# Experts' low parts on two engines, and a batch-norm chain of which part is done ahead and part behind

### What does this kernel compute?

```python
def _L0_gnn_ref(x, adj, router_w, router_b, expert_w, bn_gamma, bn_beta):
    top1 = jnp.argmax(x.mean(axis=1) @ router_w + router_b, axis=-1)
    W = expert_w[top1]
    support = jnp.einsum('bnh,bhk->bnk', x, W)
    out = jnp.einsum('bnm,bmk->bnk', adj, support)
    s = jax.ops.segment_sum(out.sum(axis=1), top1, num_segments=n_exp)
    ss = jax.ops.segment_sum((out * out).sum(axis=1), top1, num_segments=n_exp)
    cnt = ...                       # graphs of each expert, times 256 nodes
    mean = s / cnt
    var = ss / cnt - mean * mean
    inv = jax.lax.rsqrt(var[top1][:, None, :] + BN_EPS)
    y = (out - mean[top1][:, None, :]) * inv * bn_gamma[top1][:, None, :] + bn_beta[top1][:, None, :]
    return jax.nn.relu(y)

h = jnp.maximum(_layernorm(x, axis=-1), 0.0)
x = x + _L0_gnn_ref(h, adj, ...)
h = jnp.maximum(_layernorm(x, axis=-1), 0.0)
x = x + _L1_gnn_ref(h, adj, adj, ...)      # attention, 16 heads of 32
```

### Which lines change?

At the start, VectorE makes the even-numbered low blocks of the experts and GpSimd the odd-numbered ones. GpSimd makes two of its eight between the layer norms of the first two graphs and six behind the second, ahead of its splits of the first adjacencies; each engine counts its blocks with a semaphore of its own.

Between the phases, VectorE forms the graph sums of the first 31 graphs before it takes the statistics of the last, and those of the last graph alone behind them. It spreads scale and shift for graphs 0 and 1 only before the end of phase one, and for the other 30 at the beginning of phase two; what this needs is kept in the tile of the moments (`kept`). GpSimd waits for that at the beginning of its frames. Scale and shift are applied to graph 0 by GpSimd for two of its four blocks and by ScalarE for the other two.

```diff
@@ start, GpSimd @@
+                def expert_low(e):
+                    for k in range(KT * e + 1, KT * (e + 1), 2):
+                        pool.wait_ge(expert_hi_ready, k + 1)
+                        pool.tensor_tensor(expert_lo[:, k], raw_w[:, k], expert_hi[:, k].bitcast(F32),
+                                           ALU.subtract).then_inc(expert_lo_pool, 1)
+
                 normaliser(0, 0)
+                expert_low(0)
                 normaliser(0, 1)
+                for e in range(1, E):
+                    expert_low(e)
                 split_adj(0, 0)
                 split_adj(0, 1)
@@ start, VectorE @@
                 def expert_low(e):
-                    for k in range(KT * e, KT * (e + 1)):
+                    for k in range(KT * e, KT * (e + 1), 2):
                         dve.wait_ge(expert_hi_ready, k + 1)
                         dve.tensor_tensor(expert_lo[:, k], raw_w[:, k], expert_hi[:, k].bitcast(F32),
-                                          ALU.subtract).then_inc(expert_lo_ready, 1)
+                                          ALU.subtract).then_inc(expert_lo_dve, 1)
@@ start, TensorE (SyncE waits in the same way) @@
-                pe.wait_ge(expert_lo_ready, KT * E)
+                pe.wait_ge(expert_lo_dve, KT * E // 2)
+                pe.wait_ge(expert_lo_pool, KT * E // 2)
@@ shared by both phases @@
+        kept = out_moments[:].rearrange("p b k s -> p (b k s)")
+        kept_onehot = kept[:, 480:480 + E * B].rearrange("p (e b) -> p e b", e=E)
+        eab = kept[:, 480 + E * B:480 + E * B + 2 * E * KT].rearrange("p (s e k) -> p s e k", s=2, e=E)
+
+        def apply_bn_to(dve, bs, then):
+            count = bs.stop - bs.start
+            pv = kept[:, 0:E * KT * count].rearrange("p (b k e) -> p b k e", b=count, k=KT)
+            for s in range(2):
+                then(dve.tensor_tensor(pv, kept_onehot[:, :, bs].rearrange("p e b -> p b e").unsqueeze(2).to_broadcast([P, count, KT, E]),
+                                       eab[:, s].rearrange("p e k -> p k e").unsqueeze(1).to_broadcast([P, count, KT, E]), ALU.mult))
+                then(dve.tensor_reduce(bn_apply[:, s, bs], pv, AX_X, ALU.add))
@@ end of phase one, VectorE @@
                         if not more:
                             count_graphs()
+                            graph_sums(slice(0, B - 1), B - 1)
+                            return
+                def graph_sums(bs, ready):
+                    dve.wait_ge(out_moments_ready, ready)
+                    m = out_moments[:, bs].rearrange("p b k s -> p s k b")
...
+                def last_graph():
+                    dve.wait_ge(out_t_ready, B)
+                    for k in range(KT):
+                        op = dve.bn_stats(out_moments[:, B - 1, k], out_t[:, 1, k])
+                    op.then_inc(out_moments_ready, 1)
+                    graph_sums(slice(B - 1, B), B)
+                    expert_sums()
...
+                    dve.tensor_scalar(evar, evar, BN_EPS, None, ALU.add).then_inc(bn_var_ready, 1)
+                    then(dve.tensor_copy(kept_onehot, onehot))
+                    dve.wait_ge(bn_inv_step, 1)
...
+                    apply_bn_to(dve, slice(0, 2), then)
-                for s in range(2):
-                    pv = pick.rearrange("p e k b -> p (e k b)").rearrange("p (b k e) -> p b k e", b=B, k=KT)
...
-                    then(dve.tensor_reduce(bn_apply[:, s], pv, AX_X, ALU.add))
@@ start of phase two @@
-            for k in range(KT):
+            for k in range(HALF if isinstance(i, int) and b == 0 else KT):
                 op = pool.tensor_scalar(y[:, k], y[:, k], scale_shift[:, 0, k:k + 1], scale_shift[:, 1, k:k + 1],
                                         ALU.mult, ALU.add)
...
         apply_bn(0, 0)
         double_adj(0, 0)
+        pool.wait_ge(bn_rest_step, 4)
...
+        act.wait_ge(scale_shift_ready, 1)
+        act.wait_ge(landed[0], 32)
+        for k in range(HALF, KT):
+            act.activation(y[:, k], y[:, k], ACT.Identity, bias=scale_shift[:, 1, k:k + 1],
+                           scale=scale_shift[:, 0, k:k + 1]).then_inc(first_y_ready, 1)
...
+        apply_bn_to(dve, slice(2, B), then)
         frames(dve, steps_of(DVE_AT, DVE_ADD, DVE_ZERO), near, far)
...
+                if isinstance(i, int) and b == 0:
+                    pe.wait_ge(first_y_ready, HALF)
                 pe.wait_ge(y_ready, b + 1)
```

More of the change, by code:

```diff
@@ L99, in build @@
         expert_hi_ready = sem("expert_hi_ready")
-        expert_lo_ready = sem("expert_lo_ready")
+        expert_lo_dve = sem("expert_lo_dve")
+        expert_lo_pool = sem("expert_lo_pool")
         pads_ready = sem("pads_ready")
@@ L198, in build @@
             einv = tmp(E, KT)
-            eab = tmp(2, E, KT)
             etmp = tmp(E, KT)
@@ L229, in _ @@
                 load_x(1, 0)
-                sp.wait_ge(expert_lo_ready, KT * E)
+                sp.wait_ge(expert_lo_dve, KT * E // 2)
+                sp.wait_ge(expert_lo_pool, KT * E // 2)
                 def pair(i, last):
@@ L477, in pair @@
                         op.then_inc(out_moments_ready, 1)
+                def graph_sums(bs, ready):
+                    dve.wait_ge(out_moments_ready, ready)
+                    m = out_moments[:, bs].rearrange("p b k s -> p s k b")
+                    half = float(N // 2)
+                    dve.tensor_tensor(gtmp[:, 0, :, bs], m[:, 1], m[:, 1], ALU.mult)
+                    dve.tensor_tensor(gtmp[:, 1, :, bs], m[:, 4], m[:, 4], ALU.mult)
+                    then(dve.tensor_tensor(gsum[:, 0, :, bs], m[:, 1], m[:, 4], ALU.add))
+                    then(dve.tensor_tensor(gtmp[:, 0, :, bs], gtmp[:, 0, :, bs], gtmp[:, 1, :, bs], ALU.add))
+                    then(dve.tensor_tensor(gsum[:, 1, :, bs], m[:, 2], m[:, 5], ALU.add))
+                    dve.tensor_scalar(gsum[:, 0, :, bs], gsum[:, 0, :, bs], half, None, ALU.mult)
+                    then(dve.scalar_tensor_tensor(out=gsum[:, 1, :, bs], in0=gtmp[:, 0, :, bs], scalar=half, in1=gsum[:, 1, :, bs],
+                                                  op0=ALU.mult, op1=ALU.add))
@@ new lines, in expert_sums @@
+                def expert_sums():
+                    mask = onehot.unsqueeze(2).to_broadcast([P, E, KT, B])
+                    for s in range(2):
+                        then(dve.tensor_tensor(pick, gsum[:, s].unsqueeze(1).to_broadcast([P, E, KT, B]), mask, ALU.mult))
+                        then(dve.tensor_reduce(esum[:, s], pick, AX_X, ALU.add))
+                def last_graph():
[5 more added lines that the diff above has]
+                    expert_sums()
+                    for s in range(2):
+                        then(dve.tensor_tensor(emean[:, s], esum[:, s], ecount.unsqueeze(2).to_broadcast([P, E, KT]), ALU.mult))
+                    then(dve.tensor_tensor(etmp, emean[:, 0], emean[:, 0], ALU.mult))
+                    then(dve.tensor_tensor(evar, emean[:, 1], etmp, ALU.subtract))
+                    dve.tensor_scalar(evar, evar, BN_EPS, None, ALU.add).then_inc(bn_var_ready, 1)
+                    then(dve.tensor_copy(kept_onehot, onehot))
+                    dve.wait_ge(bn_inv_step, 1)
+                    then(dve.tensor_tensor(eab[:, 0], einv, bn_gb[:, 0], ALU.mult))
+                    then(dve.tensor_tensor(etmp, emean[:, 0], eab[:, 0], ALU.mult))
+                    then(dve.tensor_tensor(eab[:, 1], bn_gb[:, 1], etmp, ALU.subtract))
+                    apply_bn_to(dve, slice(0, 2), then)
@@ L482, in _ @@
                 pair(PAIRS - 1, True)
[L485 to L496, removed]
-                for s in range(2):
-                    then(dve.tensor_tensor(pick, gsum[:, s].unsqueeze(1).to_broadcast([P, E, KT, B]), mask, ALU.mult))
-                    then(dve.tensor_reduce(esum[:, s], pick, AX_X, ALU.add))
@@ L500, in _ @@
[L500 to L506, removed]
@@ L507, in _ @@
-                then(dve.tensor_tensor(etmp, emean[:, 0], eab[:, 0], ALU.mult))
-                then(dve.tensor_tensor(eab[:, 1], bn_gb[:, 1], etmp, ALU.subtract))
-                for s in range(2):
-                    pv = pick.rearrange("p e k b -> p (e k b)").rearrange("p (b k e) -> p b k e", b=B, k=KT)
-                    then(dve.tensor_tensor(pv, onehot.rearrange("p e b -> p b e").unsqueeze(2).to_broadcast([P, B, KT, E]),
-                                           eab[:, s].rearrange("p e k -> p k e").unsqueeze(1).to_broadcast([P, B, KT, E]), ALU.mult))
-                    then(dve.tensor_reduce(bn_apply[:, s], pv, AX_X, ALU.add))
+                last_graph()
@@ L604, in build @@
         phase_two(nc, ctx, hinted, wait_alone, wait_past, x_rows, adj_rows, scratch, out_rows, attn_hi, attn_lo, ident, ident16,
-                  neg_half, bn_apply, h[:, 0], h[:, 1], out_t[:, 0], out_t[:, 1], graph_landed)
+                  neg_half, bn_apply, apply_bn_to, h[:, 0], h[:, 1], out_t[:, 0], out_t[:, 1], graph_landed)
 FRAME = 100 * H
@@ L636, in phase_two @@
```

(10 more changed lines are left out.)

### What does the profiler show before the change?

One profiled execution on the slowest core, in us unless ns is written; L12 is line 12 of the kernel. 1 busy time (PEld: TensorE's weight loads), 2 busy tenths in 40 slices (PEclk: granted clock), 3 DMA queues, 4 the chain that ended last, 5 costly groups with the idle time before them and its releaser, 6 DMA issues.

```text
span 1617.6 us, 53791 instructions
## 1 busy us (share of the span) xinstructions
PE 1493.6 (92%) x16642; PEld 1273.2 (79%) x16642; DVE 1327.6 (82%) x4209; ACT 1252.3 (77%) x3633; POOL 1089.8 (67%) x1323
## 2 busy tenths in 40 slices
PE   3999999984899999999999999999999999999985
PEld 3888888874787888888888888888888888888874
DVE  5555555554898999999999999999999999999984
ACT  4555555531888899988999988899888999888974
POOL 3433334423777887787778888887777788888864
PEclk9999999996999999999999999999999999999997
DMA  5444444321787877777777777777777787767766
GB/s 182 143 143 143 136 139 137 134 90 65 138 157 151 163 158 161 163 157 166 170 169 168 160 151 156 163 157 164 159 160 165 174 167 164 161 149 161 163 107 118
DMA packets 599202, 243.98 MB, mean 151 GB/s; under 512 B 545906, under 2 KB 562290, under 8 KB 599154
## 3 DMA queue, kind: packets, MB, share of 16 engines
q1 hardware_dynamic: 599154, 243.38, 66.6%
HBM read 75.52 MB, written 33.55 MB: 67 GB/s over the span
## 4 chain that ended last, share of the span: by engine, by line
PE 32%; DVE 14%; ACT 9%; issue 8%; DMA 3%; SPq 3%; POOL 2%; DVEq 1%; ACTq 0%; POOLq 0%
PE ps_g L1110 16%; PE ps_g L1126 11%; ACT prob L917 5%; DMA pt<-prob 3%; DVE a L1006 3%; ACT prob L925 3%; SPq L775 2%; DVE nonzero L1014 2%; PE ps_s L1140 2%; POOL prob L848 2%; DVE partials L970 2%; DVE x L963 2%; DVE result L1040 1%; PE ps_o L1159 1%; ACT ot_raw L904 1%
## 5 line engine op out<-in xcount | busy, mean ns | idle before, releaser
L848 POOL TENSOR_TENSOR prob<-prob 128x512 f16<-128x512 f32 x512 | 593.1, 1171 | 199.5 <-ACT prob L925 186.4
L917 ACT ACTIVATE prob<-a,least 128x256 f32<-128x256 f32 x1024 | 509.6, 500 | 29.5 <-DVE least L1006 16.9
L1006 DVE CUSTOM_DVE_ANT_0 a<-ps_s,bias 128x256 f32<-128x256 f32 x1024 | 375.7, 418 | 19.9 <-DVE nonzero L1014 7.0
L1110 PE MATMUL ps_g<-h2t,attn_hi 128*128 128x256 f32 x2048 | 339.9, 289 | 6.7 <-DVE h2t L980 3.3
L1014 DVE TENSOR_REDUCE nonzero<-a 128x2 f32<-128x512 f32 x512 | 338.9, 678 | 2.6 <-issue 2.6
L925 ACT ACTIVATE prob<-prob 128x512 f16<-128x512 f32 x512 | 315.5, 622 | 16.5 <-DMA pt<-prob 7.4
L1110 PEld LDWEIGHTS ps_g<-h2t,attn_hi 128*128 128x128 f32 x2048 | 284.5, 191 | 16.2 <-DVE h2t L980 10.2
L1159 PE MATMUL ps_o<-pt,v 128*32 128x256 f16 x6144 | 189.1, 276 | 57.8 <-DMA pt<-prob 57.8
L1159 PEld LDWEIGHTS ps_o<-pt,v 128*32 128x32 bf16 x6144 | 158.6, 98 | 78.6 <-issue 66.5
L1110 PE MATMUL ps_g<-h2t,attn_lo 128*128 128x256 f32 x1024 | 207.5, 285 | 0.0
L917 ACT ACTIVATION_READ_ACCUMULATOR prob<-a,least 128x1 f32 x1024 | 193.6, 189 | 1.5 <-issue 1.5
(11 more groups left out here) (108 smaller groups left out, 2636.5 us busy)
## 6 DMA issues: line engine op xcount, KB each, us to landing
x_in<-in_x SPq DMA_DIRECT2D x32, 512.0 KB, 4.3
out_t_scratch<-out_t SPq DMA_DIRECT2D x32, 512.0 KB, 3.0
h<-in_x SPq DMA_DIRECT2D x32, 512.0 KB, 5.4
out_t<-out_t_scratch SPq DMA_DIRECT2D x32, 512.0 KB, 4.2
out<-result SPq DMA_DIRECT2D x64, 256.0 KB, 2.3
adj_t_in<-in_adj_t SPq DMA_DIRECT2D x32, 256.0 KB, 3.2
adj_in<-in_adj SPq DMA_DIRECT2D x32, 256.0 KB, 5.5
pt<-prob SPq DMA_TRANSPOSE x512, 3.3
```

Source lines behind the costliest of these rows:

```text
L848: pool.tensor_tensor(prob16[:, h % 4, 1], prob[:, h % PROBS], prob16[:, h % 4, 0], ALU.subtract).then_inc(p_lo_ready, 1)
L917: op = act.activation(prob[:, h % PROBS, t], a[:, h % AS, t], ACT.Exp, bias=least[:, h % AS, t:t + 1], scale=-1.0, accum_out=row_sum[:, u, ...
L1006: op = dve.tensor_tensor_reduce(a[:, h % AS, t], ps_s[:, h % QUAD, t], bias[:, u, t], -1.0, BIG, ALU.add, ALU.min, least[:, h % AS, t:t + 1])
L1110: op = pe.matmul(ps_g[:, QK_BANK[t], w * N:(w + 1) * N], (attn_hi, attn_lo)[s][:, w * KT + k, t * P:(t + 1) * P], h2t[:, m, k], start=((s, ...
```

### What were the times without the change?

| what | value |
|---|---|
| time, median of 3 | 1619.68 us (1619.15 to 1620.67) |
| profiled execution, own time | 1619.39 us |
| its span in the trace | 1617.6 us |
| PE busy | 1493.6 us (92%) |
| DVE busy | 1327.6 us (82%) |
| ACT busy | 1252.3 us (77%) |
| POOL busy | 1089.8 us (67%) |

### What happened to the run time?

The kernel needs nearly the same time, 0.27% less.

The changed kernel took 1615.1 us, the median of 11 runs (1610.81 to 1619.46), against 1619.77 us for the kernel before in the same comparison (11 runs, 1616.87 to 1621.65). The ratio is 0.9973, with a 95% interval of 0.9961 to 0.9985: by that ratio 4.4 us less, between 2.4 and 6.3. The forecast was 1614.9 us.

What follows compares the result with a forecast made beforehand. TensorE was taken to wait at the start for the last expert low part and between phases for VectorE's batch-norm chain. Savings of 0.9 + 0.9 + 2.7 + 0.3 = 4.8 us gave 1614.9 us, range 1612.8 to 1617.2.

Steps and rivals of the forecast that it cites:

- The graph sums: Gap between the phases: summing 31 graphs before the last statistics leaves one graph's five dependent steps, 1.05 us; 0.9 us saved.
- The spread of scale and shift for two graphs only: Gap between the phases: 3.58 us of spreading becomes four small steps for two graphs, 0.84 us; 2.7 us saved.
- The step from there to the first residual: Beginning of phase two: halving GpSimd's 2.17 us of batch norm is mostly hidden behind VectorE's remaining spread; 0.3 us saved.
- The start: Before the first support matmul: low parts shared by VectorE and GpSimd end 1.2 us sooner, taken as 0.9 us saved.
- the lead is carried whole to the end: From both stretches to the kernel's end: all 4.8 us remain, since each later step waits for these.
- the strongest way to the other side: Phase two: different alignment of engines and transfers costs each graph 0.25 us, 8 us in all, about 1623 us; slower 0.04.

### Why was the prediction right in its sum, and which of its steps were wrong?

Forecast were 4.8 us less; measured were 4.4 (ratio 0.9973, 0.9961 to 0.9985). Two of the four terms were right, two were not. As the traces show them, the four terms are 0.15, 0.93, 2.64 and −0.62 us, and 0.08 were lost between the second and the third: together 3.0 us, not 4.8. That the measured time came within 0.4 us of the forecast is luck; its interval of 2.4 to 6.3 us holds 3.0 as well.

**The main cause of the outcome is the shorter gap between the phases.** From ScalarE's copy of the last graph's output to the first residual of phase two it went from 20.67 us to 17.80, 2.87 us less. With the gap changed and the start left as before it took 17.79 and 17.82 in two executions, and this kernel alone took 1612.46 us, ratio 0.9953 (0.9937 to 0.9969), and 1612.49, ratio 0.9949 (0.9934 to 0.9963). With the start changed and the gap as before it took 20.69, and the ratio was 0.9985 (0.9975 to 0.9995), 2.4 us less.

**The graph sums, forecast at 0.9 us: 0.93.** The sums of 31 graphs, taken ahead of the last graph's statistics, made these start 360.42 − 358.71 = 1.71 us after ScalarE's copy began, instead of 1.13, so 0.58 late, as forecast (0.57); the last graph's own sums then took 361.83 to 362.88, 1.05, the number forecast. Both parts could be read off the rows: small operations of VectorE that wait for each other follow at 0.20 us with 4 elements a partition and at 0.21 with 16, and the engine was idle for only 1.97 us before those statistics.

**The spread of scale and shift for two graphs only, forecast at 2.7 us: 2.64.** Four operations on 32 elements a partition took 0.90 us, where four on 512 took 3.54.

**The step from there to the first residual, forecast as 0.3 us gained: 0.62 us lost. This is a step that failed.** The forecast had VectorE end last, with the rest of the spread that it makes at the beginning of phase two, and GpSimd's halved scaling hidden behind that; it allowed for VectorE being slowed beside GpSimd. The change of blocks (0.54 us, forecast 0.5) and VectorE's rest (371.93 to 375.39, 3.46 us, forecast 3.4) came as forecast, but GpSimd ends last, and it is GpSimd that is held up. The rest's first multiplication and GpSimd's copy start together at 371.93; the copy of eight values, 0.19 us before, ends 0.07 us after the multiplication of 0.98. VectorE's next multiplication, of 1.07, falls into GpSimd's two scalings, which take 1.85 us together. TensorE waited for them until 375.29, though ScalarE's half was ready at 374.10. With ScalarE scaling all four blocks and GpSimd still, the transposes began 2.12 us after the block's first operation instead of 3.36, and the first residual 3.46 instead of 4.58. That 1.12 us went with GpSimd's part in the step; without it the step would have taken 5.11 − 1.12 = 3.99 us, an estimate, against 4.49 before: 0.5 gained.

**The start, forecast at 0.9 us: 0.15. This is the other step that failed.** The forecast let GpSimd make its last six blocks at 1.27 us each, which ends 1.2 us sooner than VectorE alone had ended, and took off 0.3 us for two engines at work at once. That allowance was far too small. Beside each other a subtraction of 128 by 512 took 1.6 us on either engine; alone it took 1.25 on GpSimd and 0.61 on VectorE. Four on GpSimd and three on VectorE took 6.46 us together; one after the other they would take 4 × 1.25 + 3 × 0.61 = 6.8. So hardly anything ran in parallel. With GpSimd still and all blocks on VectorE, the last eight took 4.91 us instead of 6.69 and the first support matmul started at 25.80, against 27.52 with the work shared and 27.67 before. The kernel before already held the hint: 0.84 us for each of the last eight blocks, with GpSimd's splits of the adjacencies beside them. Three traces with VectorE making all blocks agree: where the first split began at 18.24, 18.56 and 18.87 us, so that more and more of the splits lay beside the eight blocks, these took 6.46, 6.69 and 7.15 us. So the 0.15 us is itself within the scatter of the start: the first support matmul began at 27.36, 27.67 and 28.00 us in those three, and at 27.40 to 27.57 in the four traces with the work shared.

The Trainium skill, page "SBUF — State Buffer", section "Who interferes with whom", says that a VectorE instruction with two SBUF inputs contends with a GpSimd instruction that reads SBUF, and that the later one waits for the whole instruction rather than being slowed. By that rule sharing these subtractions gains nothing and the small copy waits for one multiplication; the trace agrees nearly with the first, by the 6.46 us against 6.8, and with the second by the copy's 1.05 against 0.19.

**A part of the lead in the first trace is no part of the change.** In the profiled pair the first residual came 3.73 us sooner, of which 0.15 is the start and 2.87 the gap. The other 0.7 lies in phase one: the first support matmuls, four at 2.07 us, came to full pace (four at 1.09) from 30.76 on, in the kernel before only the transposes from 32.87 on did. A second execution of the changed kernel started at 27.40 and had four at 1.48 us still at 30.98, and of the 0.7 nothing was left when the phase ended. The profile's clock column reads 1.00 there, so only the matmuls' own lengths show it. The Trainium skill, page "TensorE: Matmul & The Clock Gate", section "What's actually happening", says that the number of slow matmuls at a start differs from run to run; the two executions agree.

**That the lead is carried whole to the end held in the repeats, not at the edges of phase two.** From graph 5 to graph 31 the lead moved from 2.69 us to 3.77 in the profiled pair, 0.04 us a graph; a loss of 0.25 us in each graph, which the forecast named as the strongest way to the other side, did not occur. But graphs 2 and 3 lost 2.05, from 4.31 to 2.26, and the last graph 2.5: from its first residual to the end of the span it took 81.2 us, in the kernel before 78.7, in a second execution of the changed kernel 78.7 too, and in all eight traces taken 76.4 to 81.2. So 1.3 us of the lead are left at the end of the first trace. Graphs 2 and 3 go with TensorE's granted clock. In one kernel executed twice they took 80.92 us together where the clock averaged 0.96 in both, and 75.75 where it stayed at 1.00; with one graph at 0.96 the traces show 77.6 to 78.8. The kernel before had one such graph in its trace, the changed kernel two in its first trace and one in its second. The low clock explains only part of the 5.2 us: read in stretches of 2 us, the slower execution was at half clock for 6.8 us in all, which costs at most 3.4; that the rest are waits that follow from it was not traced. Against differences of this size between executions, 1.1 us sooner in the gap, with ScalarE scaling all of graph 0, and 1.7 sooner at the start, with GpSimd still, did not show in the medians.

**What stays open:** with only the gap changed the kernel took 7.6 us (5.0 to 10.2) and 8.3 us (6.0 to 10.7) less by its two ratios, where the steps of the trace give 2.9, below both intervals; with only the start changed 2.4 (0.8 to 4.0) less, where its step gives 0.15; with the whole change 4.4 and 6.6 less. In the faster trace of the kernel with only the gap changed the lead over the kernel before was 3.0 us at the first residual and 8.5 at the end, and 3.0 of what it gained on the way lie in graphs 2 and 3, where its clock stayed at 1.00 and that of the kernel before fell in one of the two. Whether the kernels enter phase two in ways that make such falls rarer on average, or whether this is the scatter of single executions, is not settled, and so it is not shown whether sharing the low blocks helps or harms the time.

### What carries over to other kernels?

Work that is put onto a second engine can be worth next to nothing, as here where VectorE and GpSimd both subtracted tiles in SBUF. Before VectorE's work is split with GpSimd, compare the length of an instruction that had the other engine beside it with one that had not, in the trace at hand. Where a chain between two phases is short of time, what needs only earlier data goes ahead of the last arrival and what is needed later goes behind the next start, counted in small dependent operations. But what is put behind the next start must not meet, on the other engine, the first thing that TensorE waits for.

### What was not expected of the hardware?

- VectorE and GpSimd gained almost nothing from working at once on subtractions of two SBUF tiles: 6.46 us for seven, against 6.8 one after the other. A GpSimd copy of eight values a partition went from 0.19 to 1.05 us beside one VectorE multiplication.
- In one kernel a TensorE wait of 2.60 us was followed by a granted clock of 0.50 (48 matmuls in 2.45 us), one of 2.29 us at the same place by full clock (1.49 us). The length of the wait alone does not decide it: in other traces 2.49 us at this place were followed by full clock and 2.40 by half. What parted the two executions there was not found; the graph in which it happened and the next took 5.2 us more in the one than in the other.
